# Dense attention layer of a four-layer graph network: where scores are masked and who subtracts the maximum

### What is the reference?

```python
def _L0_gnn_ref(xx_anchor, input, adj, weight):
    anchor_adj = jnp.einsum('md,de,ne->mn', xx_anchor, weight, input)   # 6144 x 6144
    scores = jnp.where(adj > 0, anchor_adj, NEG_PAD)
    atten = jax.nn.softmax(scores / 0.07, axis=1)
    return atten @ input

h = jnp.maximum(_layernorm(x, axis=-1), 0.0)
x = x + _L0_gnn_ref(h, L0_gnn_input, adj, L0_gnn_weight)
# then three graph-attention layers (L1, L2, L3), each on the layernorm of x,
# masked by the same adj; they follow the dense layer and need its x
```

### What was edited?

- The mask matmul and `no_edge` are gone. VectorE empties PSUM itself: `mask_scores` takes min(adj - 0.5, score) from the int32 `adj` and the scores in PSUM into the pair's slot in SBUF. For that the weight is scaled by 2^-80 ahead, so that every score is below 0.5 and a masked one is -0.5; the exponential's scale takes the factor back.
- The running maximum lies in PSUM (banks 4 and 5) and is taken from the pair in SBUF, one pair later. The scores have two PSUM slots instead of three.
- ScalarE no longer copies scores; it copies the broadcast maximum of a block to SBUF once (`copy_max`), and makes the uint8 mask by Sign from `adj`.
- GpSimd subtracts the maximum, in every pair but each second one of the last block, which VectorE takes.
- The arena has 28 pair slots, a ring over all 384 pairs; `gen` runs 29 pairs ahead of `av`. All loops over blocks are unrolled.

```diff
-        arena = sb("arena", [P, TILES * WA], F32)
+        arena = sb("arena", [P, 2 * RING_S * WA], F32)        # RING_S = PAIRS + 4
+        run_max = ps[:, 4 * 512:6 * 512]...                   # was a tile in SBUF
 # sync engine, load of adj
-                    sp.wait_ge(not_made, m - 2)
+                    sp.wait_ge(masked, 2 * (m - 2))
+                    sp.wait_ge(save_made, m - 2)
 # GpSimd
+            for b in range(BLOCKS_A):
+                pool.wait_ge(mb_copied, b + 1)
+                for t in range(PAIRS):
+                    n = b * PAIRS + t
+                    if not by_vector(n):
+                        pool.tensor_tensor(pair(n), pair(n), maxb[:, b % 2, :].unsqueeze(1).to_broadcast([P, 2, WA]),
+                                           ALU.subtract).then_inc(sub_done, 1)
 # TensorE
-            def gen(b, t):
+            def gen(n):
...
-                    pe.wait_ge(evac_done, n - 2)
+                    pe.wait_ge(masked, n - 1)
...
                     pe.matmul(o, key_hi[:, c], g_hi, start=True, stop=False)
                     pe.matmul(o, key_hi[:, c], g_lo, start=False, stop=False)
-                    pe.matmul(o, key_lo[:, c], g_hi, start=False, stop=False)
-                    mm = pe.matmul(o, negI[:, :], notb[:, (t // 2) % 3, m:m + WA], start=False, stop=True)
+                    mm = pe.matmul(o, key_lo[:, c], g_hi, start=False, stop=True)
...
+            def column_max(n):
+                if n >= PAIRS and n % PAIRS == 1:
+                    row_max_t(n // PAIRS - 1)
+                if n >= PAIRS and n % PAIRS == 2:
+                    row_max_b(n // PAIRS - 1)
+            for n in range(AHEAD):                             # AHEAD = RING_S + 1
+                gen(n)
+                column_max(n)
+            for m in range(STEPS):                             # STEPS = 16 * 24
+                av(m)
+                if m + AHEAD < STEPS:
+                    gen(m + AHEAD)
+                if m + AHEAD < STEPS + PAIRS:
+                    column_max(m + AHEAD)
 # ScalarE
-                act.activation(S[:, 2 * t:2 * t + 2, :], src[:, :, 0:WA], ACT.Copy).then_inc(evac_done, 1)
-                act.activation(saveb[...], notb[:, g % 3, :], ACT.Copy, scale=-1.0, bias=1.0).then_inc(save_made, 1)
+                act.activation(saveb[...], adjb[:, m % 3, :], ACT.Sign).then_inc(save_made, 1)
+                act.activation(maxb[:, b % 2, :], bank(7, WA), ACT.Copy).then_inc(mb_copied, 1)
+            LATER = AHEAD - 3
+            for n in range(STEPS + LATER):
+                if n % 2 == 0 and n < STEPS:
+                    save(n // 2)
+                if n >= LATER:
+                    if (n - LATER) % PAIRS == 0:
+                        copy_max((n - LATER) // PAIRS)
+                    exps(n - LATER)
 # VectorE
-                dve.tensor_scalar(notb[:, g % 3, :], adjb[:, g % 3, :], 0, None, ALU.is_le).then_inc(not_made, 1)
+            def mask_scores(n):
+                if n >= RING_S:
+                    dve.wait_ge(av_done, n - RING_S + 1)
+                dve.wait_ge(scores_ready, n + 1)
...
+                dve.scalar_tensor_tensor(out=pair(n), in0=two[:, n % 2], scalar=-0.5, in1=scores(n), op0=ALU.add,
+                                         op1=ALU.min).then_inc(masked, 1)
-                    dve.tensor_tensor(run_max[:, :, :], run_max[:, :, :], src, ALU.max).then_inc(max_done, 1)
+                    dve.tensor_tensor(run_max, run_max, pair(n), ALU.max).then_inc(max_done, 1)
-            def sub(b, t):
-                dve.tensor_tensor(S[:, 2 * t:2 * t + 2, :], S[:, 2 * t:2 * t + 2, :],
-                                  bank(7, WA).unsqueeze(1).to_broadcast([P, 2, WA]), ALU.subtract
+            for n in range(STEPS):
+                if n >= RING_S and (n - RING_S) % PAIRS == PAIRS - 1:
+                    take((n - RING_S) // PAIRS)
+                mask_scores(n)
+                if n >= PAIRS and n % PAIRS == 1:
+                    column_max(n // PAIRS - 1)
+                if n >= 1:
+                    keep_max(n - 1)
+                if n >= 1 and n % PAIRS == 0:
+                    row_max(n // PAIRS - 1)
```

More of the change, by code:

```diff
@@ L23 @@
 MASKED = -2.0 ** 100
+SHRINK = 2.0 ** -80
 WA = 384
@@ L33 @@
 SAVES = TILES // SAVE
+SPARE = 4
+RING_S = PAIRS + SPARE
+STEPS = BLOCKS_A * PAIRS
+AHEAD = RING_S + 1
 WG = 2 * WA
@@ L43 @@
 CHUNKS = TILES // CHUNK
-CONSTS = 5
+CONSTS = 3
 X_LOADS = 4
@@ L81, in sem @@
             return ctx.enter_context(nc.semaphore(name))
-        arena = sb("arena", [P, TILES * WA], F32)
-        S = arena[:, :].rearrange("p (t w) -> p t w", w=WA)
+        arena = sb("arena", [P, 2 * RING_S * WA], F32)
+        S = arena[:, :].rearrange("p (t q w) -> p t q w", q=2, w=WA)
         third = [arena[:, i * N:(i + 1) * N] for i in range(3)]
@@ L97, in program @@
         X = sb("X", [P, TILES, D], F32)
-        ADJ, NOT, SAV = 3 * GROUP * WA, 3 * GROUP * WA // 2, 2 * SAVE * WA // 4
-        stage = sb("stage", [P, ADJ + NOT + SAV], I32)
+        ADJ, SAV = 3 * GROUP * WA, 2 * SAVE * WA // 4
+        stage = sb("stage", [P, ADJ + SAV], I32)
         adjb = stage[:, 0:ADJ].rearrange("p (s w) -> p s w", s=3)
-        notb = stage[:, ADJ:ADJ + NOT].bitcast(BF16).rearrange("p (s w) -> p s w", s=3)
-        saveb = stage[:, ADJ + NOT:ADJ + NOT + SAV].bitcast(U8).rearrange("p (s w) -> p s w", s=2)
+        saveb = stage[:, ADJ:ADJ + SAV].bitcast(U8).rearrange("p (s w) -> p s w", s=2)
         stagef = stage[:, :].bitcast(F32)
@@ L105, in program @@
         U_of = [U0, U1, U0]
-        hT_blk, neg_o, exp_o = (stagef[:, TILES * E + i * WG:TILES * E + (i + 1) * WG] for i in range(3))
+        hT_blk, neg_o, exp_o, h_blk = (arena[:, 3 * N + i * WG:3 * N + (i + 1) * WG] for i in range(4))
         Wraw = stagef[:, ADJ:ADJ + 4 * D].rearrange("p (l f) -> p l f", l=4)
-        a_rows = stagef[:, ADJ + NOT:ADJ + NOT + LAYERS * 2 * D].rearrange("p (l f) -> p l f", l=LAYERS)
-        w_dot = stagef[:, ADJ + NOT + LAYERS * 2 * D:ADJ + NOT + (LAYERS * 2 + 1) * D]
+        a_rows = stagef[:, ADJ + 4 * D:ADJ + 4 * D + LAYERS * 2 * D].rearrange("p (l f) -> p l f", l=LAYERS)
+        w_dot = stagef[:, ADJ + 10 * D:ADJ + 11 * D]
         G = sb("G", [P, 4 * WA], F32R)
-        run_max = sb("run_max", [P, 2, WA], F32)
-        o_buf = run_max[:, :, :].rearrange("p a w -> p (a w)")
+        maxb = sb("maxb", [P, 2, WA], F32)
+        o_buf = maxb[:, :, :].rearrange("p a w -> p (a w)")
         part_max = sb("part_max", [P, WA], F32)
-        h_blk = sb("h_blk", [P, WG], F32)
         max_c = sb("max_c", [P, SUB_A], F32)
         identF = sb("identF", [P, P], F32)
-        negI = sb("negI", [P, P], BF16)
         WX = sb("WX", [P, LAYERS, E], F32)
@@ L149, in program @@
         adj_in = [sem(f"adj_in{i}") for i in range(3)]
-        not_made, save_made = sem("not_made"), sem("save_made")
+        w0_ready, masked, save_made = sem("w0_ready"), sem("masked"), sem("save_made")
         saved = [sem(f"saved{i}") for i in range(2)]
[L152 to L156, removed]
+        scores_ready, max_done, part_ready, mT_ready, mc_ready, mb_ready, mb_copied = (
+            sem(n) for n in ("scores_ready", "max_done", "part_ready", "mT_ready", "mc_ready", "mb_ready",
+                             "mb_copied"))
+        sub_done, sub_dve, exp_done, av_done, rden_ready, num_taken = (
+            sem(n) for n in ("sub_done", "sub_dve", "exp_done", "av_done", "rden_ready", "num_taken"))
         pre_step, wh_ready, wh_taken, s_ready, s_taken = (
@@ L187, in g_slot, with pair, scores, by_vector @@
             return G[:, (b % 2) * 2 * WA:(b % 2 + 1) * 2 * WA]
+        def pair(n):
+            return S[:, n % RING_S]
+        def scores(n):
+            return ps[:, 2 * (n % 2) * 512:(2 * (n % 2) + 2) * 512].rearrange("p (q w) -> p q w", q=2)[:, :, 0:WA]
+        run_max = ps[:, 4 * 512:6 * 512].rearrange("p (q w) -> p q w", q=2)[:, :, 0:WA]
+        last_block = (BLOCKS_A - 1) * PAIRS
+        def by_vector(n):
+            return n >= last_block and n % 2 == 1
         def turn(k, q):
@@ L216, in load_adj @@
                 m = b * GROUPS + g
-                if not isinstance(m, int) or m >= 3:
-                    sp.wait_ge(not_made, m - 2)
+                if m >= 3:
+                    sp.wait_ge(masked, 2 * (m - 2))
+                    sp.wait_ge(save_made, m - 2)
                 sp.dma_start(adjb[:, g % 3, :], adj_in_d[ds(b, 1), g].rearrange("o p w -> p (o w)")
@@ L251, in adj_block @@
                         store_mask(b, (g - 5) // 3)
-                    if g == 5 and not (isinstance(b, int) and b in (0, BLOCKS_A - 1)):
+                    if g == 5 and b not in (0, BLOCKS_A - 1):
                         sp.wait_ge(scores_ready, b * PAIRS + 1)
                         load_g(b + 1)
[L256 to L259, removed]
+            for b in range(BLOCKS_A):
+                adj_block(b, b == 0)
             store_mask(BLOCKS_A - 1, 3)
@@ L262, in _ @@
```

(165 more changed lines are left out.)

### What does the profiler show before the change?

The page is one execution under the profiler, slowest core; times in us unless marked ns, Lnnn a source line. Parts: engine busy times, 40 slices in busy tenths (PEclk is TensorE's granted clock), DMA queues, the critical chain, the costliest instruction groups (busy, mean ns, idle before and its releaser), DMA issues.

```text
span 2880.5 us, 58439 instructions
## 1 busy us (share of the span) xinstructions
PE 2759.6 (96%) x22274; PEld 2593.2 (90%) x22274; DVE 2303.3 (80%) x3259; ACT 1026.2 (36%) x1355; POOL 1.2 (0%) x9
## 2 busy tenths in 40 slices
PE   5899999999999999899999997999999979999999
PEld 3688888888888888799999997999999979999998
DVE  5788888888888888788888886888888868887877
ACT  5777777777777778500001001011111110000000
POOL 0000000000000000000000000000000000000000
PEclk8999999999999999999999998999999989999999
DMA  6644454445444543022222211222221212222222
GB/s 256 234 174 169 184 189 176 169 180 190 178 169 179 189 170 143 2 83 68 67 68 82 67 67 51 67 67 76 74 67 67 67 50 76 74 73 77 67 83 78
DMA packets 69599, 328.88 MB, mean 114 GB/s; under 512 B 6320, under 2 KB 7216, under 8 KB 68784
## 3 DMA queue, kind: packets, MB, share of 16 engines
q1 hardware_dynamic: 69424, 326.26, 31.7%
HBM read 279.84 MB, written 46.40 MB: 113 GB/s over the span
## 4 chain that ended last, share of the span: by engine, by line
PE 93%; DVE 4%; DMA 1%; ACT 1%; issue 1%; SPq 0%; DVEq 0%; ACTq 0%
PE ps L484 54%; PE ps L412 17%; PE ps L384 5%; PE ps L387 5%; PE ps L386 4%; PE ps L385 4%; PE ps L342 1%; PE ps L345 1%; DMA stage<-adj_dram 1%; DVE run_max L820 1%; PE ps L332 1%; PE ps L402 1%; DVE stats L740 0%; ACT arena L590 0%; DVE part_max L824 0%
## 5 line engine op out<-in xcount | busy, mean ns | idle before, releaser
L954 DVE SCALAR_TENSOR_TENSOR arena<-arena,T,key_hi 128x768 f32<-128x768 uint8 (+1 forms) x1152 | 1143.8, 1016 | 270.3 <-PE ps L484 265.9
L484 PE MATMUL ps<-U,arena 128*128 128x129 f32 x9216 | 1036.4, 275 | 18.3 <-DVE arena L954 18.3
L484 PEld LDWEIGHTS ps<-U,arena 128*128 128x128 f32 x9216 | 1034.8, 192 | 21.4 <-issue 11.9
L412 PE MATMUL ps<-U,arena 128*128 128x129 f32 x4608 | 575.9, 275 | 1.7 <-ACT arena L618 1.7
L412 PEld LDWEIGHTS ps<-U,arena 128*128 128x128 f32 x4608 | 565.6, 192 | 1.9 <-ACT arena L618 1.9
L484 PEld LDWEIGHTS ps<-stage,arena 128*128 128x128 f32 x4608 | 518.5, 192 | 13.8 <-issue 8.3
L484 PE MATMUL ps<-stage,arena 128*128 128x129 f32 x4608 | 519.7, 276 | 11.4 <-DVE arena L954 11.4
L820 DVE TENSOR_TENSOR run_max<-run_max,ps 128x768 f32<-128x768 f32 x368 | 350.4, 952 | 165.1 <-PE ps L387 156.8
L605 ACT ACTIVATE arena<-ps 128x768 f32<-128x768 f32 x384 | 309.8, 807 | 214.9 <-PE ps L412 196.3
L833 DVE TENSOR_TENSOR arena<-arena,ps 128x768 f32<-128x768 f32 x384 | 359.5, 947 | 17.1 <-PE ps L402 17.1
L384 PE MATMUL ps<-G,key_hi 128*128 (+1 forms) x768 | 349.5, 455 | 10.6 <-ACT arena L605 7.1
(11 more groups left out here) (107 smaller groups left out, 926.9 us busy)
## 6 DMA issues: line engine op xcount, KB each, us to landing
stage<-adj_dram SPq DMA_DIRECT2D x192, 768.0 KB, 5.8
key_hi<-mask_scr SPq DMA_DIRECT2D x96, 1152.0 KB, 5.6
mask_scr<-stage SPq DMA_DIRECT2D x64, 576.0 KB, 3.1
G<-g_scr SPq DMA_DIRECT2D x14, 384.0 KB, 3.7
X<-x_dram SPq DMA_DIRECT2D x4, 768.0 KB, 9.3
arena<-keys_dram SPq DMA_DIRECT2D x1, 3072.0 KB, 17.2
g_scr<-key_lo SPq DMA_DIRECT2D x8, 384.0 KB, 2.8
U<-values_dram SPq DMA_DIRECT2D x1, 3072.0 KB, 15.8
```

The source lines that it names most:

```text
L412: mm = pe.matmul(bank(6, 512)[:, c * E:(c + 1) * E], S[:, 2 * t + q, c * P:(c + 1) * P], U0[:, 2 * t + q, :], start=(t == 0 and q == 0 and ...
L484: mm = pe.matmul(bank(2 * s + c // 3, 512)[:, (c % 3) * E:(c % 3 + 1) * E], pring[:, j % RING, c * P:(c + 1) * P], U_of[l][:, j, :], start ...
L954: dve.scalar_tensor_tensor(out=pring[:, j % RING, :].rearrange(two, h=2), in0=R[:, ds(q * WG, WG)].rearrange(two, h=2), scalar=T[:, j:j + ...
```

### How fast was the old version?

| | us |
|---|---|
| measured time, median of 3 runs | 2884.31 (2884.29 to 2885.07) |
| span of the profiled execution | 2880.5 |
| its busy time: TensorE matmul / VectorE / ScalarE / GpSimd | 2759.6 / 2303.3 / 1026.2 / 1.2 |
| first score matmul of the dense layer starts at | 71.97 |
| first `av` matmul starts at | 119.61 |
| last group of `av` matmuls starts at | 1170.72 |

### What happened to the run time?

| | before, us | after, us |
|---|---|---|
| measured, median | 2884.4 (4 runs) | 2790.5 (2788.8 to 2791.02, 4 runs) |
| span of the profiled execution | 2880.5 | 2788.5 |
| first score matmul of the dense layer starts | 62.7 | 62.3 |
| first `av` matmul starts | 119.6 | 116.7 |
| last `av` matmul starts | 1173.3 | 1075.5 |

What follows compares the result with a forecast made beforehand. The prediction took TensorE to bound the dense layer: pairs, block ends, filling and last pairs summed to 1096 us before and 1012 after, 84 less. It forecast 2800 us, 8 times in 10 between 2760 and 2850.

Steps and rivals of the forecast that it cites:

- TensorE bounds the layer, and a pair costs 2.40 us: Dense layer: without the mask matmul, 0.17 us twice a pair, TensorE's pair falls from 2.75 to about 2.40 us.
- GpSimd's subtraction is just hidden: Dense layer, GpSimd: subtraction scaled from small passes to 2.4 us a pair, or 1.7 by the skill, hidden under TensorE.
- The other way that the prediction feared: GpSimd takes about 3.1 us a pair and paces the layer, 75 us a block, about 2990 us; slower given 0.13.
- GpSimd's share is what lets the removal count: Dense layer, VectorE: masking and maximum passes together take about 2.0 us a pair, under 2.40; subtraction is GpSimd's.
- A block's end gives back time: Block ends: maximum queues behind a masking pass waiting for a slot while TensorE waits; estimated 4 us a block, before 2.0.
- Filling the pipeline costs 14 us more: Dense layer's start: first 29 pairs filled at VectorE's 2.0 us, 58 us; before, 24 pairs took about 44.
- The later layers stay as they are: After the dense layer: no term given; the dense layer's 84 us less was taken as the whole kernel's gain.

### Why was the prediction right, and where a step was off?

The main cause: TensorE set the pace of the dense layer, and the change takes two of its 20 matmuls a pair of key tiles. The pair falls from 2.75 to 2.40 us. With a matmul of zeros put back in the changed kernel, of the same shape as the mask's, the pair was back at 2.75 us and the kernel took 2899.5 us in place of 2790.5: 109 us hang on that matmul, and without them the rest of the change would be a loss of 0.5% against the kernel before (interval 0.3% to 0.6%). With the mask's matmul alone left out of the kernel before, so that nothing masks, the pair fell to 2.40 us as well and the kernel took 2786.6 us.

- **TensorE bounds the layer, and a pair costs 2.40 us.** Right. The prediction took 355 pairs x 2.40, 15 block ends of 4 us, 29 last pairs of 1.35 us and 3 us for the last maximum: 954 us between the first and the last value matmul. The trace has 1075.5 - 116.7 = 958.8. For the kernel before the same sum gave 1052, the trace 1053.7. (The 1.35 has a slip: 2.75 - 8 x 0.17 is 1.39, which would move the difference of the two sums by 0.2 us.)
- **GpSimd's subtraction is just hidden.** Right that it is hidden, and it was the open point; the size was too large. The prediction scaled GpSimd's small passes to 2.4 us a pair, no more than TensorE's; it runs at 1.79 (43.05 us for 24) and idles 18.8 us a block. The other way that the prediction feared, 3.1 us a pair with GpSimd setting the pace, did not come about. The Trainium skill, page "GPSIMD Engine Reference", section 3.1, led to an estimate of 1.7 us; the trace agrees within about 6%.
- **GpSimd's share is what lets the removal count.** The prediction let VectorE's two passes fit under 2.40 us and did not price a third. With the subtraction on VectorE and GpSimd idle the kernel took 2887.7 us, the time of the kernel before: three passes need 2.63 us a pair, and the block's end adds 5 us. So in this arrangement, with the masking on VectorE, 97 us of the result hang on GpSimd as well; the two parts do not add, each is needed. The kernel before without its mask matmul ran at 2.40 us a pair with GpSimd idle: what calls for GpSimd is VectorE's masking pass.
- **A block's end gives back time.** Right in mechanism: the maximum stands behind a masking pass in VectorE's queue while TensorE waits. 4 us a block were forecast, 4.3 measured, against 2.0 before; the 4 had no working behind it, so that it came so close is partly luck. TensorE waits 22.2 + 4.5 us over 12 block ends for VectorE's two reductions, 2.2 of the 4.3 us; at the block's end shown, 1.85 us for the first of them, which stands in VectorE's queue behind a masking pass of 0.95 us that itself waits 0.58 us for its slot. With VectorE's maximum and reductions moved ahead of that masking pass the kernel took 2759.0 us, 31.5 less. This part of the gain was left lying by the order of the queue alone.
- **Filling the pipeline costs 14 us more.** Wrong. Before the first value matmul the scores of 24 pairs have to be made, 29 in the changed kernel; 44 us were forecast for that before and 58 after, 29 pairs at 2.0 us. From the first score matmul to the first value matmul the trace has 119.6 - 62.7 = 56.9 us before and 116.7 - 62.3 = 54.4 after, 2.5 less. Two sizes failed. The 44 goes with a score matmul at 71.97 us that was not the first; and in the kernel before VectorE, whose pass over `adj` (L810 of that kernel) makes the "no edge" matrix, waits 11.2 us there for `adj` to land (between 55 and 120 us: total, times, longest):

```profile
DVE stage L810 <- DMA stage<-adj_dram: 11.2, 4, 5.6
```

In the changed kernel the trace puts no wait of the masking pass in that stretch down to these transfers. And two passes of VectorE do not take 2.0 us a pair when they have nothing to wait for, but 1.73: passes recorded at 0.95 us follow each other every 0.865 us. The timeline of VectorE in the changed kernel while it fills:

```profile
74.52 0.96 DVE L819 TENSOR_TENSOR ps<-ps,arena 128x768 f32<-128x768 f32 x1
75.39 0.94 DVE L810 SCALAR_TENSOR_TENSOR arena<-stage,ps 128x768 f32<-128x768 int32 x1
76.25 0.96 DVE L819 TENSOR_TENSOR ps<-ps,arena 128x768 f32<-128x768 f32 x1
77.11 0.94 DVE L810 SCALAR_TENSOR_TENSOR arena<-stage,ps 128x768 f32<-128x768 int32 x1
```

- **The later layers stay as they are.** Nearly: from the last value matmul to the end 2880.5 - 1173.3 = 1707.2 us before, 2788.5 - 1075.5 = 1713.0 after, 5.8 more. 2.1 of it lie in the step between the layers, in which the mean granted clock of TensorE was 0.96 before and 0.90 after; where the other 3.7 come from is open. That the change causes the 5.8 is not shown: the same stretch took 1715.9 us in the kernel before with nothing but its mask matmul left out.

In all: -0.4 to the start, -2.5 filling, -94.9 in the body of the layer, +5.8 behind it, -92.0 us in the profiled executions. The forecast was 84 less, so 8 us too little: the filling was put 16.5 us too dear, and the body and the later layers together ran about 9 us longer than it assumed. The two errors partly cancel, so the forecast is closer than its terms.

What the masking costs in its new place: the kernel before without its mask matmul, and with nothing that masks in its stead, took 2786.6 us. The changed kernel masks and takes 2790.5. So VectorE's masking pass, GpSimd's subtraction and the new order cost about 4 us together, which the intervals do not tell from nothing. Whether the kernel before would also gain by another order at its block ends was not tried.

### What carries over to other kernels?

Work taken off the pacing engine counts only as far as the engines that take it over stay under its new pace; write what each of them needs per unit of work before and after, from the distance of starts on a full engine, here 2.40 us for TensorE against 1.73 for VectorE with two passes, 2.63 with three, and 1.79 for GpSimd with one. Where an engine with queued work also serves a short dependent step (here a reduction at a block's end), see what stands ahead of that step in its queue: a pass that stands there holds the step, and all that wait for it, by its own time and by what it waits for (here 0.95 and 0.58 us), and putting the step first gave 31.5 us without any instruction saved.

### What did the runs show of the hardware that was not expected?

VectorE's passes of 128 x 768 32-bit elements, recorded at 0.95 to 0.96 us each, start 0.86 to 0.92 us apart when none of them has to wait: two a pair take 1.73 us (0.865 each), three 2.63. A sum of recorded durations (2.86 us for three) overstates what a full VectorE needs by about 9%. The Trainium skill, page "VectorE: DVE Perf Modes", section "Two Vector instructions with no wait between them", says: "A held instruction starts only when every earlier Vector instruction has finished." The page's conditions for being held turn on operands that start in different quarters of the partitions, and all operands here start at the first partition; the trace agrees, each pass starting up to 0.09 us before the record of the one in front ends.

GpSimd did not slow VectorE in this kernel. The masking pass takes a mean of 954 ns and the maximum 959 ns with GpSimd subtracting, and 952 and 959 ns in the kernel in which GpSimd is idle. Each of these passes has one operand in SBUF and one in PSUM. The Trainium skill, page "SBUF — State Buffer", section "Who interferes with whom", says that a VectorE instruction with at most one SBUF input outside the two-port modes does not contend with GpSimd; the trace agrees. What two SBUF inputs on VectorE would do beside GpSimd's subtraction no run here shows, nor what GpSimd's passes would take with VectorE idle.
